# Attention weights prepared in the sort, identity products in TensorE's waits, and Newton roots in the closing stage

## The chip, the cores and the metric

The kernel runs on one core of one Trainium2 chip. The metric is device time of one launch in microseconds (us), the median of several runs; a profile of one more execution goes with them. The core has five engines: TensorE (PE in the profile, PEld for its weight loads), VectorE (DVE), ScalarE (ACT), GpSimd (POOL) and SyncE (SP), which mostly issues DMAs. A name such as SPq or ACTq in a row is an engine's own DMA queue.

## The reference, cut to what matters

A picture tokenizer feeds one transformer block, whose tokens feed a graph attention that picks two of four experts for each node.

```
x: 128 images x 128 tokens x 64 x 3
tokenizer: layernorm, three 5-tall convolutions with relu and layernorm, then @ out_w
attention: h = layer_norm(x); q, kv; one head local (window 64), seven linear; x += proj; x += gelu(h2 @ W1.T) @ W2.T
graph, 16384 nodes, 262144 random edges plus one loop per node:
    h = (x @ W_gat).reshape(M, HEADS, EXPERTS)
    e = leaky_relu(a_src[src] + a_dst[dst], 0.2)
    alpha = softmax of e over the edges of each dst;   agg = segment_sum(h[src] * alpha, dst) + b_gat
    scores = _layernorm(agg, ln_gamma, ln_beta).mean over heads
    topk_s, topk_i = top_k(scores, 2);  w = softmax(topk_s)
    out = sum over experts of g[expert] * (gelu(x @ W1 + b1) @ W2 + b2)
```

`_layernorm` and `rsqrt(var + 1e-5)` occur in every stage; the last one, over the 16 scores of a node, is the one that the Newton roots compute.

## The kernel before, in words

The program has four functions that run one after another. Each is a block with a written order of instructions for each engine, with semaphores between them, and ends in a barrier of all engines.

**tokenizer_and_sort** (0 to 1032 us). TensorE runs the three convolutions for 16 groups of 8 samples, as a pipeline over steps; ACT makes the statistics, POOL the powers, gains and shifts. DVE sorts the 262144 edge keys in between: after every fourth pass (`between`, line 199) it splits one layer's input for TensorE (`split_layer`, line 183). SP loads keys and constants first (lines 351 to 356) and then serves the exchanges between partition quadrants. After the sort DVE and TensorE rank the nodes in eight banks (`rank`, line 323 on DVE, 408 on TensorE): `EARLY_BANKS` of them (line 42, four) before the last split and last convolution, the rest behind. Line 343 casts the ranks. ACT and POOL finish the last group (lines 489, 562, 571) and ACT stores it (438).

**attention** (1032 to 1706 us). SP first loads 14 weights and constants (lines 736 to 745) on semaphore `w_in`. DVE derives from them scaled weights and the node matrix (lines 1170 to 1186), TensorE multiplies them to bias rows (799 to 803), DVE copies those (1189 to 1193). TensorE, ACT and POOL wait for them: POOL at line 1067, before its first 26 look-ups (`look_up`, line 1073, indirect DMAs at 1080). Then 18 steps follow; step s works on group A = s (first layernorm), B = s - 1 (attention) and C = s - 2 (second layernorm, hidden layer, node table). On TensorE the order of a step is: 843 transposes of the input, 849 and 855 keys and queries, 862 tokens, 867, 871, 880 dots, 886 context, 893 transposes for the hidden layer, 822 its four products, 911 the second layer, 918 transposes of the soft queries, 924 of its output, 930 of prob, 935, 941, 948, 954 of the attention's output, 960 of z, 966 projection, 972 node table. All products are fp32; the profile shows each as two or four instructions. ACT evacuates, does gelu (987), prob (1031); DVE does statistics, mlp_outT (1271), h_new (1275) and x1 (1293), which the next step begins with. Where look-ups of 8 node tiles have landed, DVE counts them (1317, 1319). POOL does the powers and products with them (1116, 1118, 1128 to 1151) and, in four places of a step (`between`), 12 indirect DMAs in all. SP stores tokens, z and two tables a step (772).

**graph** (1706 to 3448 us). POOL gathers rows for most edges, TensorE picks the rest by one-hot products, DVE scans the sorted edges.

**mix_experts** (3448 to 3693 us). Nodes are worked in chunks of 24, 32, 32, 24 and 16 samples (`CUTS`), 8 samples to a group. SP loads the nodes' own rows as two strided tables (1997, 1998), then each chunk's tokens and expert outputs when the gathers of the chunk before have landed (2004, 2005), then stores the 16 groups (2008). POOL gathers one segment row per sample (2168) and, per chunk, raises the variances to -0.5 (2176); 14 gathers of the next chunk go ahead of each power. DVE (`gates`, 2045) does a first half from line 2055 to the variance at 2097, sums up the group that ACT scaled for the chunk before, waits for the power, and does a second half from 2101 to 2132. Then ACT scales the chunk's last group with 32 activations (2155) while DVE multiplies and sums the others (2037 to 2043).

What orders the closing stage is written out by hand:

```
v.tensor_scalar(var, var, 1.0 / 16, EPS, ALU.mult, ALU.add).then_inc(S("variance"), 1)
if q:
    mix(last_group(chunks[q - 1]), weighted=True)
dve.wait_ge(S("rstd"), q + 1)
...
for g in range(b.start // GB, last_group(b)):
    mix(g)
```

## Time and profile before

| | before |
|---|---|
| median of 3 runs | 3702.98 us (3699.12 to 3703.38) |
| the profiled execution, its own time | 3694.92 us |
| its span, first to last instruction | 3692.9 us |
| busy share of the span | PE 83%, PEld 64%, DVE 72%, ACT 53%, POOL 70% |
| mean granted TensorE clock | 0.898 |
| stage tokenizer and sort | 0 to 1032 us, clock 0.94 |
| stage attention | 1032 to 1706 us, clock 0.77 |
| stage graph | 1706 to 3448 us, clock 0.98 |
| stage mix | 3448 to 3693 us, TensorE unused |

The span is split by stages because each has another limit; a share of busy time over the whole span says nothing of any of them. A granted clock of 1.00 is 2.4 GHz and 0.50 is 1.2 GHz; values between are means over a stretch. In a row of the timeline the brackets give how long the engine was idle before the instruction, and what ended that idle time.

### The profile page before, as it was taken

To read this page: it belongs to the slowest core of one execution; us is meant where nothing else is said; L and a number is where in the kernel's file an instruction comes from. 1 tells how busy PE (TensorE), PEld (TensorE's weight loads), DVE (VectorE), ACT (ScalarE), POOL (GpSimd) and SP (SyncE) were. 2 spreads that over 40 slices of the span, in tenths; PEclk is the share of its full clock that TensorE was granted. 3 is DMA by queue.
4 is the path that set the end of the run, shared out by engine and by line. 5 is a ranking of instruction groups with operands and counts; after the bars stand their busy time and mean duration, and the time that the engine had idled before them with its cause. 6 is when DMAs were issued, how large, how long until landed. Compare 5 with 4: busy or idle time off the path is not lost. (4 is left out here: it accounts for less than half of the span.)

```text
span 3692.9 us, 43820 instructions
## 1 busy us (share of the span) xinstructions
PE 3048.5 (83%) x13746; PEld 2369.7 (64%) x13746; DVE 2641.2 (72%) x5178; ACT 1963.7 (53%) x5584; POOL 2579.4 (70%) x2156
## 2 busy tenths in 40 slices
PE   5999999988637888874999999999999999997000
PEld 4777777766525665652777777777777777776000
DVE  6899999986636655552557777777778777777367
ACT  4767778766314545552555555555555555554012
POOL 4667777775267766775777777777777777776584
PEclk9999999999757888886999999999999999999555
DMA  2000000010031211102122323223223222321733
GB/s 98 18 15 29 20 23 29 29 29 27 31 109 36 42 40 32 33 20 56 59 65 52 87 82 87 70 84 87 82 61 95 75 82 61 85 84 39 149 108 77
DMA packets 176062, 220.36 MB, mean 60 GB/s; under 512 B 112467, under 2 KB 142610, under 8 KB 167922
## 3 DMA queue, kind: packets, MB, share of 16 engines
q10 hardware_dynamic: 23184, 121.65, 9.3%
q1 hardware_dynamic: 99106, 76.64, 7.5%
q0 software_dynamic: 53568, 19.73, 4.5%
q8 instruction: 82, 1.34, 0.2%
q14 instruction: 122, 1.00, 0.1%
HBM read 128.40 MB, written 71.06 MB: 54 GB/s over the span
## 5 line engine op out<-in xcount | busy, mean ns | idle before, releaser
L1541 POOL DMA_INDIRECT gathered<-scratch_node_src,gather_index x1280 | 1253.8, 980 | 405.1 <-issue 389.8
L1603 PE MATMUL rows_ps<-table_plane,window_hot 128*128 128x512 f32 x6144 | 1484.2, 400 | 29.6 <-ACT quarter_rows L1708 22.3
L1603 PEld LDWEIGHTS rows_ps<-table_plane,window_hot 128*128 128x128 f32 x6144 | 1151.0, 189 | 357.7 <-issue 61.8
L387 PE MATMUL conv_out<-conv_in,w_conv 128*128 128x512 f32 x3600 | 886.8, 409 | 88.8 <-DVE conv_in L192 51.0
L387 PEld LDWEIGHTS conv_out<-conv_in,w_conv 128*128 128x128 f32 x3600 | 694.0, 193 | 280.9 <-issue 86.9
L1655 ACT ACTIVATE near_squared<-source_rows,window_rows 128x256 f32<-128x256 f32 x768 | 348.5, 502 | 457.0 <-PE rows_ps L1603 456.6
L1789 DVE TENSOR_SCALAR window_hot<-source_rows,window_rows 128x256 fp32r<-128x256 f32 x768 | 250.9, 368 | 299.7 <-PE rows_ps L1603 298.1
L224 DVE TENSOR_TENSOR keys<-keys 128x1024 f32<-128x1024 f32 x232 | 417.8, 1841 | 40.4 <-DMA keys<-keys 37.4
L1804 DVE COPY_PREDICATED rows_ps<-window_bits,rows_ps 128x512 f32<-128x512 int32 (+1 forms) x768 | 427.6, 557 | 17.9 <-PE rows_ps L1603 4.7
L549 POOL TENSOR_TENSOR stat<-stat,minus_half 128x8 f32<-128x8 f32 x64 | 134.8, 2107 | 273.5 <-ACT stat L473 273.5
L1658 ACT ACTIVATE window_hot<-near_squared,one_column 128x512 fp32r<-128x512 f32 x384 | 277.6, 723 | 12.5
L1708 ACT ACTIVATE quarter_rows<-rows_ps 128x256 f32<-128x256 f32 x384 | 147.0, 383 | 157.6 <-DVE rows_ps L1804 147.4
L219 DVE TENSOR_TENSOR keys<-keys 128x512 f32<-128x512 f32 x220 | 215.1, 1040 | 1.5
L456 ACT ACTIVATE relu<-conv_out,conv_bias 128x192 f32<-128x192 f32 (+1 forms) x256 | 96.7, 401 | 175.0 <-PE conv_out L387 104.1
L562 POOL TENSOR_TENSOR relu<-relu,ln_gain 128x1024 f32<-128x1024 f32 (+1 forms) x48 | 160.4, 3342 | 32.4 <-ACT relu L489 32.4
L2168 POOL DMA_INDIRECT segment_rows<-scratch_edge_state,end_index x128 | 140.5, 1098 | 38.7 <-issue 38.2
L489 ACT ACTIVATE relu<-relu,stat 128x128 f32<-128x128 f32 (+1 forms) x384 | 158.5, 499 | 16.1 <-POOL stat L551 15.7
L1080 POOL DMA_INDIRECT edge_blocks<-scratch_sorted_keys,block_of_node x128 | 132.4, 1034 | 45.8 <-issue 35.2
L480 ACT ACTIVATE act_dump<-relu,stat 128x128 bf16<-128x128 f32 (+1 forms) x384 | 155.7, 407 | 1.6
L1668 ACT ACTIVATE expert_hidden<-expert_hidden_ps,b_expert 128x512 f32<-128x512 f32 x128 | 81.2, 685 | 113.9 <-PE expert_hidden_ps L1582 113.8
L1886 DVE TENSOR_TENSOR_SCAN state<-rescale_and_weight,state,weighted 128x64 f32<-128x64 f32 x512 | 139.4, 355 | 0.1
L1819 DVE COPY_PREDICATED quarter_rows<-window_bits,quarter_rows 128x768 f32<-128x768 int32 (+2 forms) x192 | 129.0, 672 | 4.8 <-ACT quarter_rows L1708 0.5
(333 smaller groups left out, 4248.0 us busy)
## 6 DMA issues: line engine op xcount, KB each, us to landing
source_rows<-scratch_src_rows ACTq DMA_DIRECT2D x32, 1536.0 KB, 7.5
scratch_edge_state<-state ACTq DMA_DIRECT2D x32, 768.0 KB
gathered<-scratch_node_src,gather_index POOLq DMA_INDIRECT x1280
scratch_expert_out<-expert_out ACTq DMA_DIRECT2D x16, 1024.0 KB
ring<-gathered SPq DMA_DIRECT2D x32, 400.0 KB, 3.0
x_raw<-in_x_dram ACTq DMA_DIRECT2D x16, 768.0 KB, 4.0
scratch_res<-normed ACTq DMA_DIRECT2D x16, 512.0 KB, 2.6
res_group<-scratch_res SPq DMA_DIRECT2D x16, 512.0 KB
```

The source lines that it names most:

```text
L219: did(nc.vector.tensor_tensor(b[:, up, h], a[:, up, 0], a[:, up, 1], ALU.min if up == h else ALU.max))
L224: did(nc.vector.tensor_tensor(b[:, h], a[:, 0], a[:, 1], ALU.max if h else ALU.min))
L387: m = nc.tensor.matmul(out[:, bank, :].rearrange("p (b j) -> p b j", j=J), wt(a), src[par][:, b, :, dd, kh:kh + J], start=(i == 0 and q == ...
L480: o = act.activation(dump[k][:, b, :], src[:, b, :], ACT.Square, bias=stat[k][:, 1, b:b + 1], accum_out=stat[k][:, 2, b:b + 1])
L489: o = act.activation(src[:, b, :], src[:, b, :], ACT.Identity, scale=stat[k][:, 4, b:b + 1], bias=stat[k][:, 5, b:b + 1])
L562: nc.gpsimd.tensor_tensor(src[:, :, :], src[:, :, :], wide(k, gains[k]), ALU.mult).then_inc(S(f"gain{k}"), 1)
L1541: pool.indirect_dma_start(stage[par][:, f, :], None, d["node_src"], off(ap=idx[par][:, f:f + 1], axis=0))\
L1603: m = mm(gps[b % 2][:, t, :], pick_hot[b % 2][:, k, 128 * t:128 * t + 128], planes[plane][:, k, :, :].rearrange("p h c -> p (h c)"), start ...
L1655: m = act.activation(near[b % 2][:, k, :], src_row[c % 2][:, 128 * BT * b:128 * BT * (b + 1)], ACT.Square, bias=lo_of[:, 1, 2 + k:3 + k])
L1658: act.activation(pick_hot[b % 2][:, 2:4, :], near[b % 2][:, :, :], ACT.Relu, scale=-1.0, bias=one_col[:, :]).then_inc(S("hot_near"), 1)
L1789: m = v.tensor_scalar(pick_hot[b % 2][:, k, :], row_of, lo_of[:, 0, k:k + 1], None, ALU.is_equal)
L1804: v.copy_predicated(rows[:, :, 0:w], mask, rows[:, :, w:2 * w]).then_inc(S("halved"), 1)
```

## The change

The 20 weight tiles of the attention stage move into one buffer, "weights_then_scans", that is reserved from the tokenizer on and used by five tiles of the graph stage later. Their loads go to SP's queue in the tokenizer stage behind the key loads, DVE's preparation behind the building of the keys (`weights_ready`), the bias products between TensorE's fourth and fifth step, their copies behind the 18th split (`weight_sums`), the four memsets of w_2 to POOL's start there. The attention stage no longer waits for any of them. `EARLY_BANKS` is 2. In attention TensorE gets eight sets of three products of the identity with itself per step (`keep_warm`), written to banks that the next real product overwrites, and some waits are moved ahead of them. SP stores each group's table once more, as rows of 24 in a [128, ...] layout; the closing stage loads it in one DMA. There the power becomes a root of 12 dependent DVE operations, POOL only gathers, ACT scales the last two groups of chunks with over 16 samples, and DVE sums ACT's groups before the next chunk's gates.

```diff
@@ -39,7 +40,7 @@
 SAMPLES = 32
 BLOCK = EP // SAMPLES
 BANK = 16
-EARLY_BANKS = 4
+EARLY_BANKS = 2
 
 
...
@@ -196,12 +214,45 @@
             splits = [(k, s + 1 - k) for s in range(FIRST, END) for k in range(3) if 0 <= s + 1 - k < G]
             passes = [0]
 
+            def weights_ready():
+
+                v = nc.vector
+                dve.wait_ge(S("w_in"), 16 * 14)
+
+                v.tensor_scalar(w_qkv_g[:, :, :], w_qkv[:, :, :], cols[:, 0:1], None, ALU.mult).then_inc(S("prep"), 1)
+                v.tensor_scalar(w_1g[:, :], w_1[:, :], cols[:, 2:3], None, ALU.mult).then_inc(S("prep"), 1)
...
+                v.tensor_copy(hid_b[:, :], cols[:, 4:6]).then_inc(S("w_ready"), 1)
+
+            def weight_sums():
+
+                v = nc.vector
+                dve.wait_ge(S("bias_ps"), 1)
+                v.tensor_copy(qkv_b[:, :, :].rearrange("p k c -> p (k c)"), prep_ps[:, 0:256]).then_inc(S("prep"), 1)
+                v.tensor_copy(qk_bc[:, :], prep_ps[:, 256:258]).then_inc(S("prep"), 1)
+                v.tensor_tensor(hid_b[:, :], prep_ps[:, 258:260], hid_b[:, :], ALU.add).then_inc(S("prep"), 1)
+
             def between():
 
                 passes[0] += 1
                 at, rest = divmod(passes[0], PASSES_A_SPLIT)
                 if rest == 0 and at < len(splits) - 1:
                     split_layer(*splits[at])
+                    if at == 18:
+                        weight_sums()
 
             def did(i):
                 i.then_inc(S("sort"), 1)
...
@@ -265,6 +316,7 @@
             dve.wait_ge(S("sort"), count[0])
             did(nc.vector.tensor_scalar(src, src, KEY_TOP, None, ALU.bitwise_or))
             cur[0] = 1
+            weights_ready()
             for level in range(1, LOG_E + 1):
                 if level >= LOG_EP:
                     turn(level - LOG_EP)
...
@@ -354,6 +406,16 @@
             sp.dma_start(node[:, :], d["c_node"]).then_inc(S("rank_in"), 16)
             sp.dma_start(rank_c[:, :], d["c_rank"]).then_inc(S("rank_in"), 16)
             sp.dma_start(ramp[:, :], d["c_ramp"]).then_inc(S("rank_in"), 16)
+            for t, name in ((ident, "c_ident"), (headmask, "c_headmask"), (w_out, "out_w"), (w_proj, "w_proj"),
...
             for done, src, bits in exchanges:
...
@@ -402,6 +464,15 @@
             for s in range(0, LOOP0):
                 step(s, s % 2, True, s >= 1, s >= 2)
+            mm, one = nc.tensor.matmul, dict(start=True, stop=True)
+            pe.wait_ge(S("w_ready"), 1)
+
+            for k in range(2):
+                mm(prep_ps[:, 128 * k:128 * k + 128], shift1[:, :], w_qkv[:, k, :], **one)
+                mm(prep_ps[:, 256 + k:257 + k], w_qkv[:, k, :], cols[:, 1:2], **one)
+            for m in range(2):
+                last = mm(prep_ps[:, 258 + m:259 + m], w_1[0:LAT, 128 * m:128 * (m + 1)], cols[0:LAT, 3:4], **one)
+            last.then_inc(S("bias_ps"), 1)
             with pe.Fori(0, PAIRS) as i:
                 for par in range(2):
                     step(2 * i + (LOOP0 + par), par, True, True, True)
...
@@ -536,6 +607,9 @@
             pool.memset(eps[:, :], EPS).then_inc(S("zeroed"), 1)
             pool.wait_ge(S("zeroed"), ZEROED)
             pool.wait_ge(S("pool_in"), 96)
+            for i in range(2):
+                for m in range(2):
+                    pool.memset(w_2[:, m, i, LAT * (1 - i):LAT * (2 - i)], 0.0).then_inc(S("w_halves"), 1)
 
             def both_halves(k, g, par):
 
...
@@ -771,6 +815,7 @@
                     for name, cut in (("node_src", slice(0, 20)), ("node_dst", slice(20, 24))):
                         sp.dma_start(d[name].rearrange("(b t) c -> t b c", t=128)[:, bass.ds(g * GB, GB), :], tabg[par][:, :, cut])\
                           .then_inc(S(f"table_out{par}"), 16)
+                    sp.dma_start(d["node_rows"][:, bass.ds(g * GB * 24, GB * 24)], tabg[par][:, :, :].rearrange("p b c -> p (b c)")).then_inc(S(f"table_out{par}"), 16)
 
             for s in range(FIRST, END):
...
@@ -814,6 +848,11 @@
 
             def pair_columns(p):
                 return slice(128 * p, 128 * p + 128)
+
+            def keep_warm(bank):
+
+                for _ in range(3):
+                    mm(bank[:, 0:128], ident[:, :], ident[:, :], **one)
 
...
@@ -887,24 +926,30 @@
                     m.then_inc(S("ctx_ps"), 1)
                 if c:
 
+                    after(pe, S("table"), C)
+                    keep_warm(B7)
                     pe.wait_ge(S("n2"), C + 1)
-                    after(pe, S("table"), C)
                     for p in range(P2):
                         m = tr(B7[:, pair_columns(p)], cenC[:, 2 * p:2 * p + 2, :].rearrange("t b c -> t (b c)"), ident[:, :])
                     m.then_inc(S("n2T_ps"), 1)
                 if c:
+                    after(pe, S("resT_sb"), A + 1 if a else 0)
+                    after(pe, S("gelu"), C)
+                    keep_warm(B01)
                     pe.wait_ge(S("n2T_sb"), C + 1)
                     after(pe, S("resT_sb"), A + 1 if a else 0)
                     hidden_layer(1).then_inc(S("hid_ps1"), 1)
                     pe.wait_ge(S("n2T_sb"), C + 1)
                     after(pe, S("resT_sb"), A + 1 if a else 0)
                     hidden_layer(0).then_inc(S("hid_ps0"), 1)
+                    keep_warm(B7)
                     pe.wait_ge(S("gelu_chunk1"), C + 1)
                     hidden_layer(3).then_inc(S("hid_ps3"), 1)
                     pe.wait_ge(S("gelu_chunk0"), C + 1)
                     hidden_layer(2).then_inc(S("hid_ps2"), 1)
                 if c:
 
+                    keep_warm(B7)
                     for k in (2, 3):
                         pe.wait_ge(S("gelu" if k == 2 else f"gelu_chunk{k}"), C + 1)
                     for q, k in enumerate((1, 0, 3, 2)):
@@ -912,11 +957,15 @@
                     m.then_inc(S("mlpT_ps"), 1)
                 if b_:
 
+                    pe.wait_ge(S("ctx_sb"), B + 1)
+                    keep_warm(B5)
                     pe.wait_ge(S("qs"), B + 1)
-                    pe.wait_ge(S("ctx_sb"), B + 1)
                     for p in range(P2):
                         m = tr(B5[:, pair_columns(p)], qs[:, 2 * p:2 * p + 2, :].rearrange("t b c -> t (b c)"), ident[:, :])
                     m.then_inc(S("qsT_ps"), 1)
+                if b_:
+                    pe.wait_ge(S("prob"), B + 1)
+                    keep_warm(B34)
                 if c:
 
...
@@ -949,12 +998,15 @@
                     m.then_inc(S("local_ps"), 1)
                 if b_:
 
+                    keep_warm(B34)
                     pe.wait_ge(S("O"), B + 1)
                     for p in range(P2):
                         m = tr(B6[:, pair_columns(p)], O[:, 2 * p:2 * p + 2, :].rearrange("t b c -> t (b c)"), ident[:, :])
                     m.then_inc(S("OT_ps"), 1)
                 if c:
 
+                    pe.wait_ge(S("hnew"), C + 1)
+                    keep_warm(B7)
                     pe.wait_ge(S("z"), C + 1)
                     for p in range(P2):
...
@@ -1061,11 +1112,7 @@
             tt = nc.gpsimd.tensor_tensor
             pool.memset(con[:, :, :].rearrange("p k b -> p (k b)"), -0.5).then_inc(S("pool_ready"), 1)
             pool.memset(qs[:, :, :].rearrange("p b c -> p (b c)"), 0.0).then_inc(S("pool_ready"), 1)
...
-            pool.wait_ge(S("w_in"), 16 * 14)
-            pool.wait_ge(S("pool_ready"), 6)
+            pool.wait_ge(S("pool_ready"), 2)
             half = con[:, 0, :]
             off = bass.IndirectOffsetOnAxis
...
@@ -2027,6 +2039,22 @@
             def ready():
 
                 dve.wait_ge(S("node"), count_ops[0])
+
+            def rsqrt(to, x, whole, part):
+
+                did(v.tensor_scalar(whole.bitcast(I32), x.bitcast(I32), 1, None, ALU.logical_shift_right))
+                ready()
+                did(v.tensor_copy(part, whole.bitcast(I32)))
+                ready()
+                did(v.tensor_scalar(to.bitcast(I32), part, -1.0, float(0x5F3759DF), ALU.mult, ALU.add))
+                ready()
+                for _ in range(3):
+                    did(v.tensor_tensor(part, to, to, ALU.mult))
+                    ready()
+                    did(v.scalar_tensor_tensor(part, part, -0.5, x, ALU.mult, ALU.mult))
+                    ready()
+                    did(v.scalar_tensor_tensor(to, part, 1.5, to, ALU.add, ALU.mult))
+                    ready()
 
             def mix(g, weighted=False):
 
...
@@ -2094,10 +2122,9 @@
                 ready()
                 did(v.tensor_reduce(var, own[:, b, 4:20], AX.X, ALU.add))
                 ready()
-                v.tensor_scalar(var, var, 1.0 / 16, EPS, ALU.mult, ALU.add).then_inc(S("variance"), 1)
-                if q:
-                    mix(last_group(chunks[q - 1]), weighted=True)
-                dve.wait_ge(S("rstd"), q + 1)
+                did(v.tensor_scalar(var, var, 1.0 / 16, EPS, ALU.mult, ALU.add))
+                ready()
+                rsqrt(rstd, var, pen, mean)
                 did(v.tensor_tensor(sums, sums, wide16(rstd), ALU.mult))
                 ready()
                 did(v.tensor_tensor(sums, sums, each(vec[:, 0, :]), ALU.mult))
@@ -2132,14 +2159,18 @@
                 did(v.tensor_tensor(top[:, b, :], w[:, 0, b, :], wide4(var), ALU.mult))
 
             for q, b in enumerate(chunks):
+                if q:
+                    for g in by_act[q - 1]:
+                        mix(g, weighted=True)
                 gates(q, b)
                 ready()
                 dve.wait_ge(S(f"h_in{q}"), 16)
                 dve.wait_ge(S(f"y_in{q}"), 16)
                 v.tensor_copy(one[:, 0, b], one[:, 2, b]).then_inc(S("mix_weights"), 1)
-                for g in range(b.start // GB, last_group(b)):
+                for g in range(b.start // GB, by_act[q][0]):
                     mix(g)
-            mix(last_group(chunks[-1]), weighted=True)
+            for g in by_act[-1]:
+                mix(g, weighted=True)
 
         @block.scalar
...
@@ -2150,37 +2181,23 @@
                 act.activation(w[:, 0, b, :], w[:, 0, b, :], ACT.Exp).then_inc(S("weights"), 1)
                 act.wait_ge(S("mix_weights"), q + 1)
                 act.wait_ge(S(f"y_in{q}"), 16)
-                for sample in range(last_group(b) * GB, b.stop):
-                    for ex in range(EXPERTS):
-                        m = act.activation(y[:, sample, ex, :], y[:, sample, ex, :], ACT.Identity, scale=top[:, sample, ex:ex + 1])
-                m.then_inc(S(f"mixed{last_group(b)}"), 1)
+                for g in by_act[q]:
+                    for sample in range(g * GB, (g + 1) * GB):
+                        for ex in range(EXPERTS):
+                            m = act.activation(y[:, sample, ex, :], y[:, sample, ex, :], ACT.Identity, scale=top[:, sample, ex:ex + 1])
+                    m.then_inc(S(f"mixed{g}"), 1)
 
         @block.gpsimd
         def _(pool):
-            pool.memset(con[:, 0, :], -0.5).then_inc(S("pow_constant"), 1)
-            pool.wait_ge(S("pow_constant"), 1)
-
-            MEANWHILE = 14
-
-            def fetch(q, first, last=B):
-
-                for b in range(chunks[q].start, chunks[q].stop)[first:last]:
-                    pool.indirect_dma_start(seg[:, b, :], None, d["edge_state"], bass.IndirectOffsetOnAxis(ap=end_i[:, b:b + 1], axis=0))\
+            for q, b in enumerate(chunks):
+                for k in range(b.start, b.stop):
+                    pool.indirect_dma_start(seg[:, k, :], None, d["edge_state"], bass.IndirectOffsetOnAxis(ap=end_i[:, k:k + 1], axis=0))\
                         .then_inc(S(f"ends{q}"), 16)
-
-            fetch(0, 0)
-            for q, b in enumerate(chunks):
-                if q + 1 < len(chunks):
-                    fetch(q + 1, 0, MEANWHILE)
-                pool.wait_ge(S("variance"), q + 1)
-                nc.gpsimd.tensor_tensor(one[:, 3, b], one[:, 2, b], con[:, 0, b], ALU.pow).then_inc(S("rstd"), 1)
-                if q + 1 < len(chunks):
-                    fetch(q + 1, MEANWHILE)
```

## Rows read from the trace of the kernel before

**Rows 1.** Windows, attention stage (busy us by engine, instructions; clock; DMA share; GB/s):
```profile
1032.00:1706.00 674.00, 486.12 (x2588) 359.18 (x2588) 344.98 (x740) 299.10 (x706) 476.21 (x419) 0.77 0.18 43
```

**Rows 2.** Timeline, tokenizer stage: start us, duration us, engine, line, operands [idle before <-releaser]:
```profile
85.78 0.96 DVE L190 CAST conv_in<-relu 128x1536 fp32r<-128x1536 f32 x1 [12.01 <-POOL relu L568]
...
970.09 5.03 DVE L304 TENSOR_SCALAR rows_not_above<-ramp,last_destination 128x512 fp32r<-128x512 f32 x2 [0.36 <-PE conv_out L418]
...
1025.65 2.36 DVE L343 CAST block_of_node<-blocks_below 128x128 uint32<-128x128 f32 x1
1027.96 0.34 ACTq L438 DMA_DIRECT2D scratch_res<-normed  x1
```

**Rows 3.** Timeline, start of the attention stage:
```profile
1032.35 1.60 DVE L1161 TENSOR_SCALAR keys<-keys 128x2048 int32<-128x2048 int32 x1 [4.34 <-PEq L60]
...
1044.75 1.10 POOL L1080 DMA_INDIRECT edge_blocks<-scratch_sorted_keys,block_of_node  x1 [10.48 <-DMA w_att<-in_att_dram]
...
1090.34 0.90 PE L941 MATMUL bank<-ident,nA 128*128 128x128 f32 x3 [32.56 <-POOL nA L1141]
```

**Rows 4.** Instructions of line 1293 (count: ns min/median/max, first and last start):
```profile
L1293 DVE TENSOR_TENSOR x<-bank,u_plus_bias x16: 691/692/693, 1124.0 to 1659.0; 128x512 f32<-128x512 f32 x16
```

**Rows 5.** Windows of one attention step, columns as in the first group:
```profile
1288.00:1294.00 6.00, 5.22 (x8) 1.97 (x7) 1.52 (x7) 4.59 (x13) 3.25 (x3) 0.50 0.00 0
...
1305.00:1314.50 9.50, 8.47 (x34) 7.44 (x35) 2.60 (x5) 2.55 (x5) 7.82 (x8) 0.50 0.41 57
```

**Rows 6.** Timeline of one attention step, PE, POOL and ACT:
```profile
1269.16 1.91 PE L966 MATMUL bank<-w_proj,attn_outT 128*128 128x128 f32 x8
...
1280.16 1.04 POOL L1118 TENSOR_TENSOR cenC<-cenC,statC 128x512 f32<-128x512 f32 x1
...
1284.10 0.60 PE L893 MATMUL bank<-ident,cenC 128*128 128x128 f32 x4
...
1290.81 5.53 PE L911 MATMUL bank<-hidden,w_mlp_halves 128*128 128x512 f32 x8 [0.78 <-ACT hidden L987]
...
1295.20 0.24 ACT L1031 ACTIVATION_READ_ACCUMULATOR prob<-bank,minus_dots_max 128x1 f32 x1
...
1298.47 0.66 PE L924 MATMUL bank<-ident,mlp_outT 128*128 128x128 f32 x4 [1.69 <-DVE mlp_outT L1271]
...
1299.83 1.06 PE L935 MATMUL bank<-context,qsoftT 128*128 128x128 f32 x8
...
1306.03 1.11 PE L960 MATMUL bank<-ident,cenC 128*128 128x128 f32 x4 [1.33 <-POOL cenC L1148]
```

**Rows 7.** Instructions of lines 2176 and 2089, closing stage (ns min/median/max):
```profile
L2176 POOL TENSOR_TENSOR of_each_node<-of_each_node,minus_half_each x5: 3832/4211/5469, 3497.5 to 3669.4; 128x24 f32<-128x24 f32 x2, 128x32 f32<-128x32 f32 x2, 128x16 f32<-128x16 f32 x1
...
L2089 DVE TENSOR_SCALAR of_each_node<-of_each_node x5: 174/177/180, 3494.0 to 3667.6; 128x24 f32<-128x24 f32 x2, 128x32 f32<-128x32 f32 x2, 128x16 f32<-128x16 f32 x1
```

**Rows 8.** Timeline, closing stage:
```profile
3580.91 0.29 DVE L2061 TENSOR_TENSOR edge_and_loop_weight<-segment_rows,of_each_node 128x128 f32<-128x128 f32 x1 [5.30 <-DMA segment_rows<-scratch_edge_state,end_index]
...
3603.73 0.69 DVE L2101 TENSOR_TENSOR segment_rows<-segment_rows,of_each_node 128x512 f32<-128x512 f32 x1 [10.08 <-POOL of_each_node L2176]
...
3612.39 7.75 ACT L2155 ACTIVATE expert_outputs<-expert_outputs,max_score 128x64 f32<-128x64 f32 x32 [1.61 <-DVE of_each_node L2139]
...
3621.67 0.32 SPq L2004 DMA_DIRECT2D tokens<-scratch_h  x1
...
3627.01 0.17 DVE L2055 TENSOR_SCALAR of_each_node<-edge_count 128x24 f32<-128x24 f32 x1
...
3644.93 0.56 DVE L2101 TENSOR_TENSOR segment_rows<-segment_rows,of_each_node 128x384 f32<-128x384 f32 x1 [6.32 <-POOL of_each_node L2176]
...
3662.03 0.17 DVE L2055 TENSOR_SCALAR of_each_node<-edge_count 128x16 f32<-128x16 f32 x1
...
3679.42 7.75 ACT L2155 ACTIVATE expert_outputs<-expert_outputs,max_score 128x64 f32<-128x64 f32 x32 [1.30 <-DVE of_each_node L2139]
...
3689.18 0.69 DVE L2043 TENSOR_TENSOR tokens<-tokens,expert_outputs 128x512 f32<-128x512 f32 x1
```

146 lines of the change are left out of this document (55 added, 91 removed).

## The prediction

> **What bounds the kernel now.** I read the windows by stage first, then the timelines around the lines that change, then the idle times and their releasers. Four stages follow each other behind barriers, so each has its own bound; the graph stage (1706 to 3448 us) is not touched.
>
> In the attention stage TensorE has a granted clock of 0.77 and no engine is busy all the time [rows 1]. It is a ring of waits, one turn a step: DVE's line 1293 runs 16 times between 1124.0 and 1659.0 us, so a step takes 535.0 / 15 = 35.7 us [rows 4]. In one turn TensorE stands at 0.50, its level of 1.2 GHz, from 1288 to 1294 and from 1305 to 1314.5 us, and it is busy 5.2 of 6 and 8.5 of 9.5 us there [rows 5]: it fell behind waits on ACT, DVE and POOL, and then does work that others wait for. The start of the stage is bound by POOL: its look-ups begin at 1044.75, after 10.48 us on the last weight load, and TensorE's line 941 waits for POOL until 1090.34 [rows 3].
>
> The closing stage looks bound by POOL, which issues 128 indirect gathers and has five powers of 3.8 to 5.5 us between them [rows 7]. But its last chunks are bound by DVE: SP sees the gathers of chunk 3 landed at 3621.67, and DVE begins that chunk at 3627.01, and the last one at 3662.03 [rows 8]. So POOL's time counts only up to where DVE takes over.
>
> **The change, part by part.** Everything is reckoned on the profiled execution, 3694.92 us around a span of 3692.9; the median of the three runs is 3702.98, and I carry the difference over to it.
>
> *Closing stage.* DVE starts chunk 2 (samples 56 to 87) at 3580.91 when its gathers have landed [rows 8]. Two powers lie ahead of them on POOL, 4.2 and 5.5 us [rows 7], with about 0.4 in gaps, and the constant's memset, some 0.5: the start moves to 3570.3. From there DVE and ACT are chained. First half of the gates: 3603.73 - 3580.91, less the wait of 10.08 and the 2.6 of a group's three sums that ran ahead of it (the last, line 2043, takes 0.69 [rows 8], the middle one as much, the first twice that less overhead), 10.2 us. A Newton root is 12 dependent operations of 0.18 us [rows 7] and 0.04 between them, 2.6. Second half to ACT's start: 3612.39 - 3603.73 = 8.7. Now ACT scales two groups, 2 x 7.75 [rows 8], and DVE, whose next gates stand behind both, waits and sums the second, 2.6: it is free at 3609.9. The gathers of chunk 3, landed at 3621.67 when SP goes on [rows 8], come three powers earlier, at 3605 to 3606, just in time. Chunk 3: 3644.93 - 3627.01 - 6.32 - 2.6 = 9.0, root 2.6, second half 7.7 (8.7 in the ratio of the first halves), ACT 15.5, sums 2.6: 3647.3. Chunk 4, both halves: 3679.42 - 3662.03 less POOL's power of 3.8 [rows 7] and 0.1 = 13.5, root 2.6: ACT starts at 3663.4, and the tail of 13.5 from there to 3692.9 is as before: 3676.9. **Gain 16.0.** The powers themselves were worth 20.9; the rest is eaten by the second ACT group, which buys DVE nothing where it must wait for it. Ends: 20.9 if the waits vanish, 9 if gathers slow down beside the roots. The node rows now come as one load with long runs; it is earlier, but gathers set chunk 0's start, so I take nothing.
>
> *Start of the attention stage.* Without the weights' wait and four memsets POOL starts its look-ups some 0.8 us after the stage's first instruction, 1033.1 for 1044.75: 11.6. But now they run beside DVE's line 1161 (1.60 us [rows 3]) and two more passes of at most its length. A DVE cast of only 128 columns took 2.36 us beside a POOL operation [rows 2], so such pairs exclude each other: 0 to 4.8 us come back; I take 3, as a look-up also gets in between. **Gain 8.6**; TensorE's, ACT's and SP's parts of the start stay in POOL's shadow of 32 us [rows 3]. The Trainium skill (SBUF — State Buffer, "Who interferes with whom") says that a cast or tensor_scalar of DVE in its two-port mode and GpSimd block each other for the whole instruction. By that rule all 4.8 us come back and the gain is 6.8; the trace agrees as far as the cast's 2.36 us goes.
>
> *The same work in the sort.* The weights' 13 DVE operations are put behind the key build at about 42 us; the wait of 12.01 us for POOL at 85.78 [rows 2] swallows their 3 us, and the 14 loads are issued by SP from 25 us on, ahead of nothing that is awaited. If the cover were gone they would cost 3. The three sums after split 18 fall where DVE has no wait: +0.8. Six small products on TensorE and four memsets on POOL lie in waits: 0, at most 2. With two early rank banks instead of four the last convolution and ACT's chain behind it end 8.7 us sooner, but DVE has two banks more to do after it, and its end, 1028.0 with the cast, is as late as ACT's last store, issued at 1027.96 [rows 2]. The cast gets short (-2.1), but POOL's two passes now meet rank work, as at 970.09 where two of 0.45 took 5.03 [rows 2] (+4.1). Between -4 and +2, I take 0.
>
> *Identity products.* Eight sets of three a step. Four fp32 products of this shape take 1.06 us at the full clock and 1.91 at half [rows 6], so a set is 0.75 or 1.4. Where the clock holds, the step from line 960 to line 960 (1268.25 to 1306.03 [rows 6]) becomes: to the end of POOL's line 1118 at 1281.2, 12.95 (TensorE reached 893 only at 1284.10, 2.9 later); to line 911, 6.7 less an estimated 0.9 for two products at half clock, 5.8; 911 itself shrinks from 5.5 to 2.2, but then the new order rules: TensorE waits for prob and does a set before the transposes of line 924 that DVE's h_new waits for. ACT's prob ends at 1295.44, 4.6 behind 911 [rows 6]; with a set of 0.75 and some 0.3 for the transposes of qs that stand between, 5.7, for 7.66 now; where DVE has two counts ahead of mlp_outT it stays near 7.6. From 924 to 960, 7.56. Sum 32.0 or 33.9, mean 33.0. POOL's own work, 476 of 674 us [rows 1] or 25 a step, and the gaps of its 12 indirect transfers come to some 29 to 31, so it goes little lower. The hole before 924 stays 4 to 6 us with two sets in it, so I expect the clock still to fall there in part, and add 0.7: 33.7. **Gain 15 x 2.0 = 30**, between a loss of 51 (below) and a gain of 50. The last, emptier step gives 1. A third table store on SP, one a step, has nothing waiting behind it but the last: +0.5.
>
> Sum: -16.0 - 8.6 + 0.8 - 30 - 1 + 0.5 = -54.3. From 3694.9 that is 3640.6, and for the median 3649.
>
> **The rivals.** *The clock doesn't hold.* For it: 1.4 us in 4 to 6 us of idling may be too little. Then the gain of the steps is 0 and only start and closing are left, -25: 3678. Against it: in most holes the sets fill over half. *The fills end up on the path (slower).* At half clock a set is 1.4 us; the one ahead of the hidden layer has a hole of 0.7, the ones between hidden halves about 0.7, the one behind prob none. That is +3.2 a step, 16 times +51, less 25: 3729. It decides from +1.6 us a step. Against it: the rows around 1500 us hold the full clock for most of a step. *POOL alone binds the step.* If every hole is warm, steps go to 32 us, and the total to 3625. *The closing change does nothing in the end,* since DVE is the bound: each second ACT group holds it 7.75 us; with the gathers slower too the stage gains 5, 3660. All of these read the same way in the trace: who released line 1113, 924 and 2061.
>
> **How the numbers follow.** Forecast 0.58 (with the weaker closing stage, 3635 to 3665), clock not held 0.26, POOL-bound 0.09, fills on the path 0.07. The range goes from 3620, the POOL-bound case with a full closing gain, to 3684, the clock not held with the weaker lock figure. About 0.2% (7 us) is what a measurement of this kernel can tell from no change. Faster 0.91: the first three cases but for a sliver; within it 0.03; slower 0.06.
>
> **What would show it.** Right: POOL's look-ups start within 2 us of the stage; line 1293 spaced 33 to 34.5 us with a stage clock near 0.9; ACT's line 2155 in pairs of groups with DVE idle some 5 us before the second; no POOL power in the closing stage; the final stage 228 us long. Wrong: a clock still at 0.77, L924 released by ACT's prob at more than 6 us behind 911, or lines 1170 ff. waiting for loads at 42 us.

## The result, and the profile after

| | before | after |
|---|---|---|
| median | 3701.05 us (4 runs, 3697.56 to 3703.38) | 3646.22 us (4 runs, 3642.78 to 3650.05) |
| the profiled execution, its own time | 3694.92 us | 3642.78 us |
| its span | 3692.9 us | 3640.9 us |
| mean granted TensorE clock | 0.898 | 0.926 |

The ratio is 0.9853, with a 95% interval of 0.9836 to 0.9870: 48 to 61 us faster. The forecast was 3649, and a gain of 54.3. The two profiled spans differ by 52.0 us, and landmarks of the trace divide that: the first instruction of POOL in the attention stage, DVE's first and last x1 (line 1293 before, 1314 after), SP's first DMA of the graph stage and of the closing stage, the end.

| stretch | before | after | forecast | measured |
|---|---|---|---|---|
| tokenizer and sort | 1032.3 | 1033.8 | +0.8 | +1.5 |
| start of attention to the first x1 | 91.65 | 84.21 | -8.6 | -7.4 |
| 15 steps, x1 to x1 | 535.06 | 507.40 | -30 | -27.7 |
| last x1 to the graph stage | 47.32 | 46.11 | -0.5 | -1.2 |
| graph | 1742.5 | 1742.9 | 0 | +0.4 |
| closing stage | 244.1 | 226.5 | -16.0 | -17.6 |

**The steps.** Windows of the attention stage and of its 15 full steps in the changed kernel, and last of the same 15 steps before (the columns are those of [rows 1]: busy us of PE, PEld, DVE, ACT and POOL, clock, DMA share, GB/s):

```profile
1033.82:1671.54 637.72, 507.21 (x3344) 400.90 (x3344) 347.25 (x723) 297.74 (x706) 476.82 (x415) 0.90 0.19 47
1118.03:1625.43 507.40, 456.45 (x3086) 360.23 (x3085) 315.37 (x661) 275.76 (x657) 389.89 (x333) 0.98 0.17 39
```

```profile
1123.96:1659.02 535.06, 439.41 (x2366) 323.32 (x2365) 308.08 (x660) 277.33 (x657) 390.19 (x334) 0.82 0.16 34
```

The reader is to see the clock first: 0.98 through the steps, where the kernel before has 0.82 in the same stretch (0.77 in the whole stage [rows 1]). DVE, ACT and POOL do the same instructions as before in 28 us less. One step on the timeline, with the rows that answer to [rows 6]:

```profile
1256.77 1.12 PE L1012 MATMUL bank<-weights_then_scans,cenC 128*128 128x128 f32 x4
...
1268.40 1.04 POOL L1165 TENSOR_TENSOR cenC<-cenC,statC 128x512 f32<-128x512 f32 x1
...
1269.39 0.96 POOL L1170 TENSOR_TENSOR qexp<-qkv,qmax 128x448 f32<-128x448 f32 x1
1269.50 1.41 DVE L1222 TENSOR_TENSOR cenA<-h,statA 128x512 f32<-128x512 f32 x1
...
1269.84 0.60 PE L933 MATMUL bank<-weights_then_scans,cenC 128*128 128x128 f32 x4
...
1270.94 0.63 ACT L1067 ACTIVATE sqA<-cenA 128x512 f32<-128x512 f32 x1 [3.42 <-DVE cenA L1222]
1271.47 0.58 ACT L1033 ACTIVATE n2T<-bank 128x512 f32<-128x512 f32 x1
...
1272.07 1.28 ACT L1038 ACT_TABLE_LOAD   x1
...
1276.59 3.70 PE L956 MATMUL bank<-hidden,weights_then_scans 128*128 128x512 f32 x8
...
1281.81 0.83 PE L855 MATMUL bank<-weights_then_scans 128*128 128x128 f32 x6
...
1283.45 0.74 DVE L1292 TENSOR_SCALAR mlp_outT<-bank,weights_then_scans 128x512 f32<-128x512 f32 x1
...
1284.24 0.66 PE L973 MATMUL bank<-weights_then_scans,mlp_outT 128*128 128x128 f32 x4 [1.61 <-DVE mlp_outT L1292]
...
1291.80 0.44 PE L1012 MATMUL bank<-weights_then_scans,cenC 128*128 128x128 f32 x2 [0.66 <-POOL cenC L1195]
```

Line 1012 is the old 960, 956 the old 911, 973 the old 924. From 1012 to 956 it takes 19.8 us, from 956 to 973 7.65, from 973 to 1012 7.56. The rows between say why: POOL is done with cenC at 1269.44 and TensorE takes it up 0.4 us later (it was 2.9 late before). DVE's two counts still stand ahead of mlp_outT at 1283.45. The set of identity products (line 855) at 1281.81 lies between prob and line 973, and costs nothing here, as mlp_outT is later still.

**The start.** The look-ups and what ran beside them:

```profile
1033.86 1.60 DVE L1208 TENSOR_SCALAR keys<-keys 128x2048 int32<-128x2048 int32 x1 [1.63 <-PEq L61]
1034.66 2.18 POOL L1127 DMA_INDIRECT edge_blocks<-scratch_sorted_keys,block_of_node  x1 [0.29 <-POOL qsoft L1114]
...
1035.49 1.23 DVE L1210 TENSOR_SCALAR destinations<-keys 128x2048 int32<-128x2048 int32 x1
...
1036.76 1.23 DVE L1212 CAST edge_blocks<-destinations 128x2048 f32<-128x2048 int32 x1
1037.15 1.68 POOL L1127 DMA_INDIRECT edge_blocks<-scratch_sorted_keys,block_of_node  x1 [0.31 <-issue]
...
1039.13 0.94 POOL L1127 DMA_INDIRECT edge_blocks<-scratch_sorted_keys,block_of_node  x1 [0.30 <-issue]
...
1076.66 1.68 POOL L1175 TENSOR_TENSOR statA<-statA,minus_one_half 128x8 f32<-128x8 f32 x1
```

The first look-up begins 0.84 us after POOL's first instruction (12.44 before). It takes 2.18 us beside the end of DVE's line 1208 and all of line 1210, and the second 1.68 beside the cast of line 1212; an undisturbed one takes 0.94.

**The closing stage.** Rows that answer to [rows 8]:

```profile
3534.59 0.29 DVE L2089 TENSOR_TENSOR edge_and_loop_weight<-segment_rows,of_each_node 128x128 f32<-128x128 f32 x1 [5.28 <-DMA segment_rows<-scratch_edge_state,end_index]
...
3544.79 0.38 DVE L2045 TENSOR_SCALAR of_each_node<-of_each_node 128x32 int32<-128x32 int32 x1
...
3545.63 0.19 DVE L2052 TENSOR_TENSOR of_each_node<-of_each_node 128x32 f32<-128x32 f32 x1
...
3593.49 15.37 ACT L2187 ACTIVATE expert_outputs<-expert_outputs,max_score 128x64 f32<-128x64 f32 x64 [1.45 <-DVE of_each_node L2169]
...
3601.26 1.23 DVE L2067 TENSOR_TENSOR expert_outputs<-expert_outputs 128x1024 f32<-128x1024 f32 x1 [2.90 <-ACT expert_outputs L2187]
...
3608.90 1.23 DVE L2067 TENSOR_TENSOR expert_outputs<-expert_outputs 128x1024 f32<-128x1024 f32 x1 [4.96 <-ACT expert_outputs L2187]
...
3611.49 0.17 DVE L2083 TENSOR_SCALAR of_each_node<-edge_count 128x16 f32<-128x16 f32 x1
...
3627.45 7.75 ACT L2187 ACTIVATE expert_outputs<-expert_outputs,max_score 128x64 f32<-128x64 f32 x32 [1.30 <-DVE of_each_node L2169]
...
3637.22 0.69 DVE L2071 TENSOR_TENSOR tokens<-tokens,expert_outputs 128x512 f32<-128x512 f32 x1
```

Chunk 2 starts 120.2 us after the stage's begin (132.1 before; 121.5 forecast). DVE waited 5.28 us for its gathers there, so POOL binds up to that point. An operation of the root takes 0.19 us (the first one 0.38), and the 12 of them 2.9 us with what lies between. From chunk 3 on DVE and ACT bind: ACT scales two groups in 15.37 us, and DVE idles 2.90 and 4.96 us for them before its next gates at 3611.49. No power of POOL is left in the stage.

### The profile page after: what moved, and what is told of

The parts are those of the page before. It is cut to its first block and busy times, and to the rows that moved or that the text cites. A ratio compares the mean times of both kernels' runs of the same rounds, so it can differ in the third digit from the quotient of the medians.

```text
span 3640.9 us, 45523 instructions
## 1 busy us (share of the span) xinstructions
PE 3065.9 (84%) x14514; PEld 2407.0 (66%) x14514; DVE 2654.0 (73%) x5233; ACT 1993.0 (55%) x5712; POOL 2565.9 (70%) x2150
## 5 line engine op out<-in xcount | busy, mean ns | idle before, releaser
L275 DVE TENSOR_TENSOR keys<-keys 128x1024 f32<-128x1024 f32 x232 | 440.5, 1939 | 40.3 <-DMA keys<-keys 37.4
L1675 ACT ACTIVATE window_hot<-near_squared,one_column 128x512 fp32r<-128x512 f32 x384 | 277.6, 723 | 12.5
L1903 DVE TENSOR_TENSOR_SCAN state<-weights_then_scans,state 128x64 f32<-128x64 f32 x640 | 170.4, 354 | 0.1
```

What stands on the lines that cost most here:

```text
L275: did(nc.vector.tensor_tensor(b[:, h], a[:, 0], a[:, 1], ALU.max if h else ALU.min))
L1675: act.activation(pick_hot[b % 2][:, 2:4, :], near[b % 2][:, :, :], ACT.Relu, scale=-1.0, bias=one_col[:, :]).then_inc(S("hot_near"), 1)
L1903: m = v.tensor_tensor_scan(st[par][:, :, k], RW[:, h, :], src, st[1 - par][:, CW - 1, k:k + 1], ALU.mult, ALU.add)
```

## The experiments

Every kernel is given by its edit. Stage lengths are of its profiled execution, by the landmarks of the table above. The sort is the noisiest stage: with four early banks its end fell at 1032.3, 1034.5, 1036.4, 1036.5 and 1037.2 us in five profiles, with two at 1028.7 to 1034.4 in nine. So a part is read from its own stage, and the whole only where several runs stand behind it. Each ratio is to executions of the kernel before that ran beside that kernel; their medians are the range in the first row.

| kernel | median us | ratio to before (95%) | start | 15 steps, clock | closing |
|---|---|---|---|---|---|
| before | 3698.4 to 3702.1 | 1 | 91.65 | 535.1, 0.82 | 244.1 |
| after | 3646.2 | 0.9853 (0.9836 to 0.9870) | 84.21 | 507.4, 0.98 | 226.5 |
| no_sets | 3672.4 | 0.9927 (0.9910 to 0.9944) | 84.14 | 541.7, 0.82 | 227.1 |
| sets_only | 3675.6 | 0.9942 (0.9923 to 0.9960) | 92.33 | 507.6, 0.98 | 243.6 |
| closing_only | 3684.2 | 0.9961 (0.9946 to 0.9975) | 94.01 | 535.2, 0.83 | 227.2 |
| weights_only | 3689.0 | 0.9976 (0.9967 to 0.9986) | 84.05 | 532.5, 0.83 | 244.3 |
| one_act_group | 3636.6 | 0.9834 (0.9817 to 0.9852) | 84.07 | 507.4, 0.98 | 221.1 |
| early4 | 3648.8 | 0.9865 (0.9848 to 0.9881) | 83.80 | 507.4, 0.98 | 226.5 |
| counts_late | 3640.9 | 0.9845 (0.9828 to 0.9862) | 83.68 | 504.3, 0.97 | 226.7 |
| sets_of_one | 3657.0 | 0.9887 (0.9867 to 0.9908) | 83.52 | 522.2, 0.87 | 227.0 |
| no_prob_set | 3635.0 | 0.9823 (0.9803 to 0.9843) | 80.57 | 506.7, 0.97 | 226.7 |
| gathers_spread | 3633.9 | 0.9811 (0.9793 to 0.9828) | 84.71 | 497.8, 0.99 | 226.8 |
| all_three | 3618.2 | 0.9773 (0.9759 to 0.9787) | 84.49 | 493.1, 0.97 | 221.4 |
| all_four | 3609.6 | 0.9753 (0.9740 to 0.9766) | 83.88 | 477.9, 0.98 | 221.4 |

### Taking the change apart

**no_sets**

```
 def keep_warm(bank):
-    for _ in range(3):
-        mm(bank[:, 0:128], ident[:, :], ident[:, :], **one)
+    pass
```

> The changed kernel without the 8 sets of identity products a step; the waits that were moved ahead of them stay where they are. Theory (the granted clock is what the sets buy): the attention stage's clock falls back to 0.82 or so between DVE's x1 of the first and the last full step, the mean step goes from 33.8 to 35.7 us, and the whole to about 3646 + 28 = 3674 us. Rival (the order of the waits alone brings it): the step stays at 34 us and the whole at 3646. Rival 2 (the sets themselves cost time on the path, more than they give in some places): the whole between 3646 and 3660 at a low clock.

**sets_only, closing_only, weights_only**: the kernel before with one part of the diff each.

> The kernel before with the sets of identity products and their moved waits alone. If the parts of the change are independent: mean step 33.8 us for 35.7, closing stage 244 us as before, the start of the attention stage as before; 3701 - 28 = 3673 us. If the gain of the sets hangs on the weights being ready early, less than 20 us.

> The kernel before with the closing stage's changes alone (Newton roots, POOL only gathers, two ACT groups, own rows in one load, and the third table store that this needs). Independent parts: closing stage 226.5 us for 244.1, attention stage unchanged within 1 us (the third store costs 0 to 0.5 us at its end); 3701 - 17 = 3684 us. Rival (the third store also delays SP's loads in every step): 0.3 us a step more, 3689 us.

> The kernel before with the weights' buffer, their loads and preparation moved into the sort alone (EARLY_BANKS stays 4). Theory: the attention stage's first x1 7 to 8 us earlier after its first instruction, the tokenizer stage 0.8 us longer (three sums on DVE), or up to 3 us if DVE's 13 operations are not hidden in its wait for POOL; 3701 - 6.5 = 3694 us. Rival (the look-ups slow down so much beside DVE's passes that nothing is left): 3701 us.

Windows over the 15 steps, first of no_sets, then of sets_only:

```profile
1118.50:1660.23 541.73, 441.24 (x2366) 324.32 (x2365) 308.59 (x661) 277.35 (x657) 390.78 (x334) 0.82 0.17 37
```

```profile
1128.70:1636.26 507.56, 455.25 (x3086) 359.17 (x3085) 316.39 (x660) 276.10 (x657) 390.21 (x333) 0.98 0.18 36
```

The same stretch takes 541.7 us without the products and 507.6 with them and nothing else, at clocks of 0.82 and 0.98. TensorE does 720 instructions more in it (3086 for 2366), and everyone is done sooner. The other executions agree: the mean granted clock of the whole is 0.896 to 0.902 in every one before, 0.901 to 0.905 in those of no_sets, 0.918 to 0.923 in those of sets_only. The products are what shortens the steps; the waits' new order alone does not. Whether it costs something is open. The profile has 541.7 us for 535.1 and 532.5 in kernels with the old order, but it is of the slowest of the four executions of no_sets, 7.7 us above their median and at their lowest clock. By medians no_sets gains 26.0 us, and weights_only and closing_only gain 9.4 and 14.2, which leaves the order no cost. By medians the products are worth 22.9 us alone (sets_only, interval 15 to 28) and 26.2 in the whole (after against no_sets); the 28 is what single profiles show.

The parts look independent: each gives in its own stage what it gives in the whole (start 84.05 and 84.21, steps 507.6 and 507.4, closing 227.2 and 226.5), and the other stages behind the sort differ by at most 2.6 us. The largest of these differences is not small against a part: the start of closing_only took 94.01 us, where no change beyond 1 us was expected. The section on the forecast comes back to it. The third table store cost nothing that can be seen (15 steps in 535.2 us with it alone; from the last x1 to the graph stage 47.55 us for 47.32). weights_only came out at 3689.0 where 3694 was expected: in its profile the start is 7.6 us shorter and the steps are 2.6.

**early4**

```
-EARLY_BANKS = 2
+EARLY_BANKS = 4
```

> The changed kernel with EARLY_BANKS = 4. I costed the move to 2 at 0, between -4 and +2. If that holds, the tokenizer stage ends within 2 us of 1034 and the whole is 3646. If two banks less early were worth more, as ACT's last chain ends 8.7 us sooner, the tokenizer stage is 3 or 4 us longer with 4.

The sort ended at 1034.5 us, and the whole differs by 2.6 us with overlapping intervals. In the profiles above, two early banks end 2.5 us sooner in the mean (1032.8 for 1035.4), in a scatter of 5 to 6 us on either side. That hints at a gain of 2 or 3 us and does not show it; what scatters in the sort was not traced.

### One product for three

**sets_of_one**: `range(3)` becomes `range(1)` in keep_warm.

> The changed kernel with one identity product in each of the 8 places for three. Theory (the clock depends on how much of the waits is filled): it falls in part, a granted clock of 0.87 to 0.95 between the first and last x1, mean step 34.5 to 35.3 us, whole 3655 to 3668. Rival 1 (any product keeps it): clock 0.98, and the step is shorter than 33.8. Rival 2 (all or nothing): clock 0.82 and 36.1 us, as without the sets.

```profile
1117.76:1639.99 522.23, 450.20 (x2606) 339.87 (x2605) 311.46 (x661) 276.57 (x657) 389.23 (x334) 0.87 0.16 38
```

The steps fall between the two: 34.8 us at a clock of 0.87. TensorE idled 1.15 us before line 933, 1.74 before 861 and 1.49 before 973 in the step at 1270 us, and line 956 took 5.29 us there for 3.70. Both rivals are out. What is saved by the 16 products fewer a step is less than what the lower clock costs.

### What holds the step at the full clock

**counts_late**

```
-for i in range(counted_by(s - 1), counted_by(s)):
-    count_in_block(i)
-if counted_by(s - 1) < counted_by(s) == NODES // 128 // BATCH:
-    ends()
 if c:
     dve.wait_ge(S("mlpT_ps"), C + 1)
...
+for i in range(counted_by(s - 1), counted_by(s)):
+    count_in_block(i)
+if counted_by(s - 1) < counted_by(s) == NODES // 128 // BATCH:
+    ends()
+if b_:
     dve.wait_ge(S("proj_ps"), B + 1)
...
```

> The changed kernel, with DVE's counts of looked-up blocks moved from ahead of mlp_outT to the place where it waits for TensorE's projection (4 us idle a step). Theory of what binds a step at the full clock: the chain mlp_outT, h_new, powers and products of POOL for z, TensorE's transposes of z and the projection behind them, so that counts ahead of mlp_outT lengthen the step by what they take (steps of 35 to 37 us for 32 to 33): the mean step goes from 33.8 to 32.7 us, the whole by 17 us down to 3629. Rival (POOL binds: it only waits longer for something else): step 33.5 or more.

My theory fell: the step was to be 32.7 us and is 33.6, and the rival, that POOL only waits longer elsewhere, had 33.5 or more. The legs of a step on TensorE, start to start, as means of 15 steps:

| kernel | z transposes to second layer | second layer to mlp_outT's transposes | those to z transposes | sum |
|---|---|---|---|---|
| before | 21.24 | 6.74 | 7.67 | 35.65 |
| no_sets | 21.22 | 7.07 | 7.75 | 36.04 |
| after | 19.95 | 6.26 | 7.57 | 33.78 |
| counts_late | 20.62 | 5.45 | 7.55 | 33.62 |
| all_four | 19.40 | 4.92 | 7.52 | 31.84 |

The counts did leave the second leg (5.5 us in 14 of the 15 steps, where two counts had made it 7.7), and 0.67 of the 0.81 us came back in the first. POOL's rows of counts_late, in one step:

```profile
1449.85 1.28 POOL L1198 TENSOR_TENSOR u_plus_bias<-u_plus_bias,weights_then_scans 128x512 f32<-128x512 f32 x1
1451.30 1.05 POOL L1139 DMA_INDIRECT scratch_dst_at_start<-node_dst_scores,start_index  x1 [0.17 <-issue]
...
1458.09 0.97 POOL L1139 DMA_INDIRECT scratch_dst_at_start<-node_dst_scores,start_index  x1 [0.31 <-issue]
1459.07 1.29 POOL L1160 TENSOR_TENSOR h_plus_x<-h,x 128x512 f32<-128x512 f32 x1
1460.30 1.68 POOL L1163 TENSOR_TENSOR statC<-statC,minus_one_half 128x8 f32<-128x8 f32 x1
1462.05 1.04 POOL L1165 TENSOR_TENSOR cenC<-cenC,statC 128x512 f32<-128x512 f32 x1
...
1473.59 0.97 POOL L1184 TENSOR_TENSOR qsoft<-qexp,qsum 128x448 f32<-128x448 f32 x1 [1.10 <-DVE qsum L1285]
...
1480.45 1.67 POOL L1193 TENSOR_TENSOR statC<-statC,minus_one_half 128x8 f32<-128x8 f32 x1 [0.83 <-DVE statC L1229]
```

From 1449.85 to 1483.20 POOL waits 1.10 us for qsum and 0.83 for DVE's statistics, and is busy or in the gap of an indirect DMA for the rest. Six indirect DMAs stand ahead of line 1160 and the powers for x1, which TensorE's first leg waits for. So POOL's queue had become the bound of that leg.

**gathers_spread**

```
-many = GATHERS[1] * (share + 1) // 4 - GATHERS[1] * share // 4
+many = (2, 3, 3, 3, 1)[share]
...
-    scatter(s, SCATTERS * (share + 1) // 4 - SCATTERS * share // 4)
+    scatter(s, many)
...
 tt(ub[par][:, :, :], cenA[:, :, :], wide(stA[:, 4, :]), ALU.mult).then_inc(S("u"), 1)
+between(s, 4)
```

> The changed kernel, with one of the three indirect DMAs that POOL issues ahead of the powers for x1 moved behind its product u, where it otherwise idles for DVE's qsum. Theory (at the full clock POOL's queue, with 2 to 4 us of waits a step left, is what binds, the powers behind x1's statistics above all): the mean step goes from 33.8 to 33.0 us, the whole by 12 us. Rival (POOL only waits longer in the next place, as TensorE and ACT bind): step 33.7, whole 3645.

A step takes 33.19 us for 33.83 (33.0 was expected), the 15 of them 9.6 less, and the whole 3633.9. One indirect DMA a step, put into a hole instead of ahead of the powers, gives half its 1.25 us.

**no_prob_set**

```
-if b_:
-    pe.wait_ge(S("prob"), B + 1)
-    keep_warm(B34)
```

> The changed kernel without the set behind prob (TensorE's wait for prob ahead of the transposes of mlp_outT goes with it); seven sets are left. If that set lies on the path of the step, as one of the rivals of the prediction had it, the step gets up to 0.8 us shorter (33.8 to 33.2 us, whole 3637 for 3646) and the clock stays above 0.95. If it holds the clock in that wait, the clock falls to 0.90 to 0.95 and the step goes to 34.3 us or more. If neither, 33.8.

The 15 steps are only 0.7 us shorter; of the 11 us in the median the profile shows 3.6 at the start and 1.5 behind the last x1. In the start the set itself takes 1.3 us at half clock, and what is left goes with a clock that rose earlier in this execution (last section); all_four, without the set and with the late rise, starts only 0.6 us sooner than all_three. Of what remains of the 11, the profile has 1.3 us in the graph stage and 0.9 in the sort, where nothing was changed, and the medians differ by 3.3 us more than the profiles do: most of the 11 us is not the set's. The clock stayed at 0.97, so this set is not what holds it. Where counts stand ahead of mlp_outT the set is hidden, elsewhere it is not: the second leg falls from 5.5 us in counts_late to 4.9 in all_four, below.

**one_act_group**

```
-[-2 if b.stop - b.start > 2 * GB else -1:] for b in chunks]
+[-1:] for b in chunks]
```

> The changed kernel, but ACT scales only the last group of each chunk, as before the change. My statement in the prediction: the second ACT group buys DVE nothing where DVE must wait for it. In chunks 1 and 2 POOL's gathers bind and nothing changes; in chunk 3 (24 samples) DVE takes 18.1 us from the weights to its next gates with two ACT groups (idle 2.9 and 5.0) and needs 4.9 + 4.9 + 2.6 = 12.4 with one. Closing stage 221 us for 226.5 (whole 3641 for 3646). Rival (the extra multiplications on DVE slow POOL's gathers down, some 1 us each, which sets chunks 1 and 2): closing stage 224 us or more.

```profile
3590.41 7.75 ACT L2187 ACTIVATE expert_outputs<-expert_outputs,max_score 128x64 f32<-128x64 f32 x32 [1.46 <-DVE of_each_node L2169]
3592.61 1.22 DVE L2067 TENSOR_TENSOR expert_outputs<-expert_outputs 128x1024 f32<-128x1024 f32 x1
...
3595.20 2.29 DVE L2065 TENSOR_TENSOR expert_outputs<-expert_outputs,max_score 128x2048 f32<-128x2048 f32 x1
...
3602.70 0.17 DVE L2083 TENSOR_SCALAR of_each_node<-edge_count 128x16 f32<-128x16 f32 x1
```

Closing stage 221.1 us, as expected from the rows. From the weights of chunk 3 to its next gates DVE takes 12.5 us for 18.2, without idle time for ACT. The rival's slower gathers do not show: the gates of chunk 3 begin 160.3 us after the stage, for 160.0.

### The versions together

> The changed kernel with counts late, one ACT group per chunk and the gathers spread, to see whether what each gives adds: -3.1 (counts, as measured between first and last x1), -5.4 (closing stage) and -12 or 0 (gathers): 3626 to 3638 us.

> The kernel of all_three, and without the set behind prob. In no_prob_set the mean step was 0.05 us shorter, the first x1 3.6 us earlier after the stage's start and the rest of the stage 1.5 us shorter. If the set lies on the path where nothing else is late, steps without counts ahead get 0.7 us shorter and the whole comes to 3608 to 3612 us. If POOL's queue binds by now, only the start and the end gain: 3613 us. If the last hole loses the clock for it: 3618 us or more.

```profile
1118.30:1596.20 477.90, 444.55 (x2996) 350.44 (x2995) 316.57 (x661) 275.76 (x657) 388.27 (x335) 0.98 0.19 41
```

all_three gives 3618.2 us, below the range that was expected. By its profile the steps gain 14.4 us on the changed kernel, where counts and gathers gave 3.1 and 9.6 singly, and the closing stage gains 5.1 for 5.4: so the parts add, and some 7 us of the 28 between the medians are in no stage that was changed. all_four gives 3609.6, inside what was expected: 2.5% faster than the kernel before, and 1.0% faster than the changed one (0.9753 / 0.9853). Its steps take 31.86 us at a clock of 0.98. The set behind prob, worth 0.05 us a step by itself, is worth more once counts and gathers are out of the way: 1.0 us a step between the two profiles, but only 0.5 to 0.6 if the whole difference of the medians (8.6 us) or of the ratios (7.4 us) is laid on the 15 steps. The second leg gives 0.6 of it; where the rest of the 1.0 comes from was not traced, and it may be the one execution.

## Why the forecast came out right, and which steps missed

The sum came within 3 us of the median, and that is in part luck: the steps gave 2.3 us less than forecast and the start 1.2 less, the closing stage 1.6 more. Within the steps and the start, too, terms that missed stood against each other.

**Steps: -30 forecast, -27.7 measured.** The mechanism, that the products hold the clock and the clock shortens the step, is shown by no_sets and sets_only. By legs the sum was 18.75 + 5.7 or 7.6 + 7.56 at the full clock, and 0.7 for a clock that falls in part. Measured are 19.95 + 5.5 or 7.7 + 7.57, and the clock did not fall: line 956 takes 3.70 us in all 16 places, where the old 911 took up to 6.55. The gain lies mostly between the transposes of z and those for the hidden layer (line 893, now 933), 12.98 us in the mean for 14.55; the forecast had 12.95. The step that failed is the rest of the first leg, from those transposes to the second layer: forecast 5.8 (6.7 less 0.9 for products at half clock), measured 6.97 in the mean, and 6.68 before. The second leg was 0.4 shorter in the mean than the forecast's half and half, as fewer steps had two counts, and the 0.7 for a clock that falls, which it did not, hid the rest.

Why the 5.8 did not come is in the rows of the step shown. ACT has sqA ahead of n2T (1270.94, before 1271.47), because DVE's cenA took 1.41 us for 0.69, and the table load of 1.28 us follows n2T as before. So n2T begins 1.63 us behind its transposes, where it was 0.63 before. The row of before that goes with line 893 at 1284.10 in [rows 6] is:

```profile
1284.73 0.60 ACT L981 ACTIVATE n2T<-bank 128x512 f32<-128x512 f32 x1 [0.60 <-PE bank L893]
```

From n2T to the second layer it takes 5.12 us for 6.08: the 0.9 came back there and was lost ahead of it. cenA takes 1.41 us in each of the 11 of 16 steps in which it starts 0.1 us behind the start of POOL's line 1170, as here at 1269.39, and 0.69 in the other five; before, that happened in 4 of 16. In the faster ring DVE meets POOL's line 1170 more often. That line 911 would shrink to 2.2 us was wrong too, but did not enter the sum, and a set of three takes 0.83 us, not 0.75.

**Start: -8.6 forecast, -7.4 measured.** POOL's look-ups did start 11.6 us sooner. The contention that I put at 3 was 1.9: from the first look-up to line 1175 it took 42.00 us, for 40.12 to line 1128 before. The forecast had nothing for the other 2.3, and that goes with the clock. Windows of the 10 us from TensorE's first transposes of nA on, before and then after:

```profile
1090.30:1100.00 9.70, 8.49 (x57) 7.78 (x58) 0.69 (x1) 5.46 (x13) 7.84 (x8) 0.85 0.32 78
```

```profile
1082.10:1092.00 9.90, 9.18 (x38) 7.75 (x39) 0.22 (x1) 4.42 (x6) 8.01 (x8) 0.52 0.22 41
```

0.85 before, 0.52 after: the rise from 1.2 GHz came later in this profile, and the transposes and products of that stretch took longer, 35.9 us from the transposes of nA to the first x1 for 33.6. The change is not the cause: closing_only has the old start and had the late rise as well (0.53 over those 10 us, 35.9 us to the first x1), which is why its start took 94.0. Against that one the new start gains 9.8 us, 11.6 less 1.9. So the total of -7.4 came near the forecast because two errors partly cancelled, 1.1 of contention and 2.3 of clock.

By the rule of the Trainium skill (SBUF — State Buffer, "Who interferes with whom") all of DVE's passes were to come back, 4.8 us as I bounded them and 4.1 as they were (1.60 and twice 1.23). 1.9 did: the first two look-ups took 2.0 us more than a plain one, and the third ran clear at 0.94 (1039.13). The trace agrees that such pairs hold each other up, but a look-up that begins inside a pass has only the rest of it ahead: the second began 0.84 us before the end of the cast and took 0.74 us more than a plain one. So what comes back is less than the length of the passes.

**Closing stage: -16.0 forecast, -17.6 measured.** Chunk 2 started 1.3 us sooner than I reckoned. The chain behind it was 39.8 us for 39.6 from chunk 2's to chunk 3's gates, 19.1 for 19.3 to ACT's start, 16.0 for 16.1 in the last chunk, and 13.45 for 13.5 in the tail. The root was put at 2.6 us and takes 2.9. That the second ACT group eats part of the gain is shown by one_act_group (5.4 us).

**Sort: +0.8 forecast, +1.5 measured**, in a stage that scatters by more than that. This term is neither confirmed nor refuted.

**The rivals.** The clock that does not hold is excluded for three products (0.98), and half true for one (0.87). Fills on the path: true of one set of eight, for 0.6 us where nothing covers it, far below the 3.2 a step of that rival. POOL alone as the bound, at 32 us a step once every hole is warm: the holes were warm, at 0.98, and the step was 33.8, so its time failed; POOL's queue shows as a bound in counts_late, and all_four, with counts and gathers moved, gets to 31.9. The closing stage that gains only 5 us is out, with 17.6; that the second ACT group holds DVE, its reason, is right.

## What to carry to other kernels

Where a serial ring of waits runs at half the matrix engine's clock, products of no use in its waits can be the cheapest gain of all: 720 more instructions took 28 us off 535 by the profiles, 23 to 26 off the whole by the medians. Put them ahead of a wait that is long anyway, and price each at the low clock too; then look again at who binds, for the next bound (here POOL's queue of indirect DMAs) shows only once the clock holds: one DMA moved out of that queue gave 0.64 us a step. A faster ring also shifts engines against each other, so look for operations that now start beside one of POOL and take longer, as cenA did. Splitting work between two engines pays only where the first doesn't have to wait for the second: read the idle time ahead of the sum, chunk by chunk.

## What the runs showed of the hardware that I had not expected

TensorE's clock can rise some 7 us sooner or later between nearly the same instructions: 2.8 us behind the first transposes of nA in the kernel before, 9.5 behind them in the changed one. Over the 10 us that begin with them it was 0.85 before and 0.52 after, 0.53 in closing_only, whose instructions there are those of before, and 0.86 in no_prob_set. That was worth 2 to 3 us at the start of the stage and makes single profiles of it differ.

A DVE subtraction of two SBUF operands (cenA, 128x512) took 1.41 us whenever it started 0.1 us behind the start of POOL's tensor_tensor of line 1170 (15 of 15 times in the two kernels), and 0.69 us beside one of POOL's indirect DMAs.
